# The 64 leftover channels of a gated scan, with the core's own tokens laid in two halves on both groups of 64 rows

## The chip, the cores and the metric

The kernel runs on the 8 cores of one Trainium2 chip; every core computes 512 of the 4 x 1024 tokens and none talks to another. The time of an execution is the device time, in microseconds (us), of the slowest core. Three runs of the kernel before gave 59.16, 59.10 and 58.92 us (median 59.1).

## The reference, cut to what matters

The first layer works on 192 inner channels (DIM is 128). The core that has the second half of a sequence needs the sum over the first half too, since the cumulative sum runs over the whole sequence.

```python
xz = einsum('bld,ed->ble', x, W_in)
x_inner, z = split(xz, 2, axis=-1)                 # 192 channels each
x_conv = silu(conv1d(x_inner, conv_w, width 3, padding 1) + conv_b)
dt = softplus(x_conv @ dt_w.T + dt_b)
A_exp = exp(A * dt)
y = cumsum(x_conv * dt * A_exp, axis=1) * A_exp    # over the tokens of a sequence
y = (y + x_conv * Dp) * silu(z)
x1 = layernorm(x + y @ W_out.T)
out = layernorm(x1 + ffn(x1))                      # 8 experts, top 2, and a shared one
```

## The kernel before, in words

Channels lie on the 128 partitions and tokens on the columns. The 192 channels make two tiles: "a" with 128 channels and "c" with 64. Each core computes its own 512 tokens and, for the sum that comes in from the left, the 512 tokens before them ("front"; where a core has the first half of a sequence, a factor `keep` of 0 drops that sum). So there are three units of 128 partitions by 512 columns. AF is tile a of the front tokens, AO is tile a of the own tokens, and C is tile c of both: rows 0 to 63 hold the front tokens and rows 64 to 127 the own ones.

**The order of the work** is written out by hand, engine by engine, and semaphores hold the engines together. Each engine runs its list in order. TensorE's list is:

- input projections into `psA`, `psC` (L239, L249), the columns that the convolution needs from outside a tile (`halo`, L255 to L257), and z into `psZA` and `psZC` (L239 as well, `project`);
- the step products for dt (`step_from`, L268; `steps_from_c`, L275; `steps_to_c`, L285). L275 contracts over 64 rows and L285 writes 64 rows; each goes as two pairs, one instruction of a pair on either half of the array;
- `fold_gate` (L306) and `fold_out` (L311), the product of the input with `center` (L322), and the products that put the skip part into the output sums (`project_skip`), all of width 136;
- `keep_warm` (L236), which multiplies a tile of zeros by itself, 128 by 128: it has 1 after the skip products, 7 behind a wait for all of dt, 10 behind a wait for the front term, then `project_y(0)`, 3 more, `project_y(1)` and 8 more;
- the transposes of x1 (L344), and the experts of the second layer.

`project_out_part` (L316) is one of the output products: 128 tokens of tile a or c against the folded `W_out`. Skip and y each need 8 (4 chunks of tokens, 2 tiles). For tile c it contracts over all 128 rows, of which rows 0 to 63 are zeros in the weights and in the data. A float32 product is two instructions on TensorE, and the profile counts it as two.

ScalarE evaluates the convolution's middle tap (L479), silu (L486, L490), softplus (L494) and exp (`decay`, L498), and splits weights for the second layer (L502 and L506). VectorE adds the outer taps (L623), makes the skip part (`gate_skip`, L704), the terms (`weigh_dt`, L654; `weigh_decay`, L660 and L666), the front sums (`keep_front_a`, `keep_front_c`, L670 and L674), the scans in four pieces of 256 columns (`cumulate`, L687) and the products that give y, 2 x 256 columns each (`gate`, L696). GpSimd builds constants, makes `decayed_z` (L933) and splits weights. Behind `project_y(1)` come the statistics of x1 (L710, L716), its inverse deviation (ScalarE, L526 and L528), the normalization (L722), the transposes, the high and low parts of x1 (L515, L728) and the first expert (L369).

Of the kernel before, what the change touches and what calls it, by code (L numbers as in the profile page):

```python
# [25 lines left out]
P = 128  # L26
T = 512
# [14 lines left out]
def build(nc, lead_1, lead_2, w_z, w_dt, w_out_gate, w13, w2, b2, out):  # L42
# [10 lines left out]
    IN_ZC, IN_ZA = slice(0, P), slice(P, 2 * P)  # L53
# [3 lines left out]
    with ExitStack() as ctx:  # L57
# [11 lines left out]
        wz_sb = sb("wz_sb", [P, 2 * P])  # L69
# [27 lines left out]
        sz = sb("sz", [P, 2, T])  # L97
# [3 lines left out]
        total = sb("total", [P, 2])  # L101
        front = sb("front", [P, 2])
        skip = sb("skip", [P, 2, T])
        decayed_z = sb("decayed_z", [P, 2, T])
        y = sb("y", [P, 2, T])
# [29 lines left out]
        own_sums = psD[:, 1:3]  # L135
        ps_dt = (psDF, psDC, psDO)
        ps_halo = psDC[:, 0:4]
# [20 lines left out]
        idle_cleared, gaps_cleared, pick_built = sem("idle_cleared"), sem("gaps_cleared"), sem("pick_built")  # L158
# [8 lines left out]
        decayed = [sem(f"decayed{u}") for u in UNITS]  # L167
        dt_weighed = [sem(f"dt_weighed{u}") for u in UNITS]
        term_ready = [sem(f"term_ready{u}") for u in UNITS]
        front_ready, summed = ([sem(f"{n}_{tile}") for tile in "ac"] for n in ("front_ready", "summed"))  # L170
        y_ready = sem("y_ready")
# [27 lines left out]
        FRONT_C, OWN_C = slice(0, CR), slice(CR, P)  # L199
        own_rows = (slice(0, P), OWN_C)  # L200
        own_unit = (AO, C)
# [24 lines left out]
        def _(pe):  # L226
# [14 lines left out]
            def project_x():  # L241

                pe.wait_ge(lead_loaded[0], 16)
                project(psA[:, 0:T], win_a, x_front).then_inc(projected, 1)
                pe.wait_ge(lead_loaded[1], 16)
                for n in range(2):
                    at = slice(n * HALF, (n + 1) * HALF)
                    for rows, x in ((FRONT_C, x_front), (OWN_C, x_own)):
                        last = pe.matmul(psC[rows, at], win_c, x[:, at], start=(n == 0), stop=(n == 1))  # L249
                last.then_inc(projected, 1)  # L250

            def halo():

                left, right = X_F + T, X_O + T
                pe.matmul(ps_halo[FRONT_C, 0:2], win_c, lead[:, X_F:X_F + T + 2:T + 1], start=True, stop=True)  # L255
                pe.matmul(ps_halo[OWN_C, 0:2], win_c, lead[:, left:right + 1:right - left], start=True, stop=True)
                pe.matmul(ps_halo[:, 2:4], win_a, lead[:, X_O:X_O + T + 1:T],  # L257
                          start=True, stop=True).then_inc(halo_projected, 1)
# [11 lines left out]
            def steps_from_c():  # L270

                for n in range(2):
                    at = slice(n * HALF, (n + 1) * HALF)
                    for rows, dst, first in ((FRONT_C, psDF, False), (OWN_C, psDO, True)):
                        last = pe.matmul(dst[:, at], wdt_sb[rows, DT_CA], xconv[rows, C, at],  # L275
                                         start=(first and n == 0), stop=(n == 1 and not first))
                        if n == 1 and not first:
                            last.then_inc(dt_multiplied, 1)

            def steps_to_c():  # L280

                for n in range(2):
                    at = slice(n * HALF, (n + 1) * HALF)
                    for rows, u in ((FRONT_C, AF), (OWN_C, AO)):
                        last = pe.matmul(psDC[rows, at], wdt_sb[:, DT_AC], xconv[:, u, at], start=False, stop=(n == 1))  # L285
                last.then_inc(dt_multiplied, 1)

            def project_steps():
# [26 lines left out]
            def project_out_part(t, src, c, start, stop):  # L315
                return pe.matmul(ps_out[c // 2][:, c % 2], src[:, t, c * P:(c + 1) * P], wout[:, t],  # L316
                                 start=start, stop=stop)
# [7 lines left out]
            def project_skip():  # L325
                pe.wait_ge(fold_copied, 2)
                pe.wait_ge(skip_ready, 2)
                for c in range(NCH):
                    for t in range(2):
                        project_out_part(t, skip, c, start=False, stop=False)  # L330

            def project_y(i):
                pe.wait_ge(y_ready, i + 1)
                for c in (2 * i, 2 * i + 1):
                    project_out_part(0, y, c, start=False, stop=False)
                for c in (2 * i, 2 * i + 1):
                    last = project_out_part(1, y, c, start=False, stop=(c % 2 == 1))
# [93 lines left out]
            keep_warm(psC, 7)  # L431
            pe.wait_ge(term_ready[AF], 1)
            keep_warm(psC, 10)
# [39 lines left out]
        def _(act):  # L473
# [14 lines left out]
            def silu_z(t):  # L488
                act.wait_ge(z_projected, t + 1)
                act.activation(sz[own_rows[t], t], (psZA, psZC)[t][own_rows[t]], ACT.Silu).then_inc(z_silu_done, 1)  # L490
# [5 lines left out]
            def decay(u):  # L496
                act.wait_ge(dt_done, u + 1)
                act.activation(ae[:, u], dt[:, u], ACT.Exp, scale=const(u, AC)).then_inc(decayed[u], 1)  # L498

# [73 lines left out]
            decay(C)  # L573
            decay(AF)
            decay(AO)
            high_w13(2)
# [35 lines left out]
        def _(dve):  # L612
            psum_A = psA[:]

            def clear():
                dve.memset(idle[:], 0.0).then_inc(idle_cleared, 1)  # L616

                dve.memset(sz[0:CR, 1], 0.0)
                dve.memset(front[0:CR, 1:2], 0.0).then_inc(gaps_cleared, 1)

# [5 lines left out]
            def taps_front():  # L626
# [6 lines left out]
                tap(AF, slice(T - 1, T), ps_halo[:, 2:3], W2)  # L633

            def taps_c():
                dve.wait_ge(middle_done, 2)
                tap(C, slice(1, T), psC[:, 0:T - 1], W0)
                dve.wait_ge(convolved, 4)
                tap(C, slice(0, T - 1), psC[:, 1:T], W2)
                dve.wait_ge(convolved, 5)  # L640
                tap(C, slice(0, 1), ps_halo[:, 0:1], W0)
                tap(C, slice(T - 1, T), ps_halo[:, 1:2], W2)

            def taps_own():
# [4 lines left out]
                tap(AO, slice(T - 1, T), ps_halo[:, 3:4], W2)  # L649
# [6 lines left out]
            def weigh_decay(u):  # L656

                dve.wait_ge(dt_weighed[u], 1)
                dve.wait_ge(decayed[u], 1)
                dve.scalar_tensor_tensor(out=ps_dt[u], in0=ps_dt[u], scalar=1.0, in1=ae[:, u], op0=ALU.mult,  # L660
                                         op1=ALU.mult, accum_out=total[:, u:u + 1]).then_inc(term_ready[u], 1)

            def weigh_decay_own():
                dve.wait_ge(dt_weighed[AO], 1)
                dve.wait_ge(decayed[AO], 1)
                dve.tensor_tensor(ps_dt[AO], ps_dt[AO], ae[:, AO], ALU.mult).then_inc(term_ready[AO], 1)  # L666

            def keep_front_a():
                dve.wait_ge(term_ready[AF], 1)
                dve.tensor_scalar(front[:, 0:1], total[:, AF:AF + 1], keep, None, ALU.mult).then_inc(front_ready[0], 1)  # L670

            def keep_front_c():
                dve.wait_ge(term_ready[C], 1)
                dve.tensor_scalar(front[OWN_C, 1:2], total[0:CR, C:C + 1], keep[0:CR], None,  # L674
                                  ALU.mult).then_inc(front_ready[1], 1)

            def half(i):
                return slice(i * HALF, (i + 1) * HALF)

            def cumulate(t, i):  # L680

                dve.wait_ge(term_ready[own_unit[t]], 1)
                dve.wait_ge(front_ready[t], 1)
                if i == 1:
                    dve.wait_ge(summed[t], 1)
                first = own_sums[:, t, HALF - 1:HALF] if i else front[:, t:t + 1]
                dve.tensor_tensor_scan(own_sums[:, t, half(i)], own_sums[:, t, half(i)],  # L687
                                       zeros[:, 0:1].broadcast_to([P, HALF]), first,
                                       ALU.add, ALU.add).then_inc(summed[t], 1)

            def gate(i):

                dve.wait_ge(summed[0], i + 1)
                dve.wait_ge(summed[1], i + 1)
                dve.wait_ge(decayed_z_ready, 2)
                dve.tensor_tensor(y[:, :, half(i)], own_sums[:, :, half(i)], decayed_z[:, :, half(i)],  # L696
                                  ALU.mult).then_inc(y_ready, 1)

            def gate_skip(t):

                u = own_unit[t]
                dve.wait_ge(silu_done, u + 1)
                dve.wait_ge(z_silu_done, t + 1)
                dve.scalar_tensor_tensor(out=skip[:, t], in0=xconv[:, u], scalar=const(u, DP),  # L704
                                         in1=sz[:, t], op0=ALU.mult, op1=ALU.mult).then_inc(skip_ready, 1)
# [134 lines left out]
            dve.wait_ge(gaps_cleared, 1)  # L840
            gate_skip(1)
            gate_skip(0)
# [199 lines left out]
```

## Time and profile before

| what | value |
|---|---|
| three runs | 59.16, 59.10, 58.92 us (median 59.1) |
| the profiled execution, its own time | 58.93 us |
| its span, slowest core (7) | 57.2 us |
| spans of the 8 cores | 56.1 to 57.2 us |
| TensorE, matmul | 51.2 us busy (90%), 308 instructions |
| TensorE, weight load | 41.0 us (72%) |
| VectorE | 40.7 us (71%), 103 instructions |
| ScalarE | 33.5 us (59%), 56 instructions |
| GpSimd | 23.7 us (42%), 34 instructions |
| chain that ended last | PE 88%, VectorE 5%, issue 1% |

The span runs from the first to the last instruction on the slowest core; the time reported for the execution is 1.7 us longer. PE is TensorE, PEld its weight loads, DVE VectorE, ACT ScalarE, POOL GpSimd. The ends of matmuls are modelled, their starts are recorded.

### The profile page before, as it was taken

How to read it: one execution, taken by the hardware profiler on the slowest of the kernel's cores; microseconds unless marked ns; L12 is line 12 of the kernel's file. 1: busy time of each engine (PE TensorE's matmuls, PEld its weight loads, DVE VectorE, ACT ScalarE, POOL GpSimd, SP SyncE). 2: the span in 40 equal slices, each digit the busy share in tenths (PEclk: the TensorE clock that was granted, in tenths of full speed). 3: DMA queues.
4: the chain of work that ended last, by engine and by line, in shares of the span. 5: the costliest groups of instructions: out<-in, count | busy, mean ns of one | idle time of the engine just before them, and what ended most of it. 6: DMA issues, size and time to landing. Idle time of an engine off the chain costs nothing.

```text
span 57.2 us, 919 instructions; the slowest of 8 cores (56.1 to 57.2 us)
## 1 busy us (share of the span) xinstructions
PE 51.2 (90%) x308; PEld 41.0 (72%) x308; DVE 40.7 (71%) x103; ACT 33.5 (59%) x56; POOL 23.7 (42%) x34
## 2 busy tenths in 40 slices
PE   2999999999999999999999999999999999996000
PEld 2994364354499999999969788887889989992000
DVE  3000469999267499996988898576899699928940
ACT  4400366979999995003348979627993767930600
POOL 6898000790000499999940000002955566200000
PEclk9999999999999999999999999999999999999975
DMA  0599989883000000000000000000000000000033
GB/s 0 122 297 207 222 261 278 289 298 117 0 0 0 11 0 0 0 0 6 0 0 0 0 0 0 0 0 0 11 0 0 0 6 0 0 0 0 0 91 93
DMA packets 1988, 3.30 MB, mean 58 GB/s; under 512 B 192, under 2 KB 1216, under 8 KB 1984
## 3 DMA queue, kind: packets, MB, share of 16 engines
q1 hardware_dynamic: 1984, 3.25, 19.8%
q8 instruction: 2, 0.03, 0.3%
q14 instruction: 2, 0.02, 0.1%
HBM read 2.99 MB, written 0.26 MB: 57 GB/s over the span
## 4 chain that ended last, share of the span: by engine, by line
PE 88%; DVE 5%; issue 1%; DVEq 1%
PE psC L236 10%; PE psD L236 10%; PE psD L268 5%; PE psD L231 5%; PE psD L229 5%; PE psD L230 5%; PE psA L239 5%; PE psZA L316 4%; PE psA L316 3%; PE psC L249 2%; PE psC L229 2%; PE psC L230 2%; PE psC L231 2%; PE psD L275 2%; PE psD L285 2%; DVE o_tm L830 2%
## 5 line engine op out<-in xcount | busy, mean ns | idle before, releaser
L967 POOL TENSOR_TENSOR h_l<-conv,h_h 128x512 fp32r<-128x512 f32 x2 | 2.6, 1300 | 10.4 <-ACT h_h L556 10.4
L236 PE MATMUL psD<-idle 128*128 128x128 f32 x32 | 5.7, 353 | 1.1 <-DVE idle L616 1.1
L236 PE MATMUL psC<-idle 128*128 128x128 f32 x50 | 6.3, 276 | 0.0
L236 PEld LDWEIGHTS psD<-idle 128*128 128x128 f32 x32 | 5.4, 261 | 1.1 <-DVE idle L616 1.1
L549 ACT ACTIVATE s_act<-psD,lead 128x512 f32<-128x512 f32 x8 | 5.4, 687 | 1.0 <-PE psD L231 0.5
L236 PEld LDWEIGHTS psC<-idle 128*128 128x128 f32 x50 | 5.9, 192 | 0.0
L933 POOL TENSOR_TENSOR decayed_z<-ae,sz 128x512 f32<-128x512 f32 x2 | 2.5, 1276 | 6.3 <-ACT ae L498 6.3
L479 ACT ACTIVATE conv<-psA,lead 128x512 f32<-128x512 f32 x2 | 1.5, 770 | 4.6 <-PE psA L239 4.6
L623 DVE SCALAR_TENSOR_TENSOR conv<-psA,lead,conv 128x511 f32<-128x511 f32 (+1 forms) x4 | 3.0, 747 | 1.2 <-ACT conv L479 1.1
L526 ACT ACTIVATE log_var<-mv,eps 128x2 f32<-128x2 f32 x2 | 0.6, 296 | 5.3 <-DVE mv L716 5.3
L835 DVE CAST pick_r<-pick 128x1024 fp32r<-128x1024 f32 x1 | 0.7, 694 | 4.2 <-POOL pick L925 4.2
L951 POOL TENSOR_TENSOR w_l<-w_raw,w_h 128x768 fp32r<-128x768 f32 x2 | 3.6, 1816 | 0.0
L967 POOL TENSOR_TENSOR h_l<-term,h_h 128x512 fp32r<-128x512 f32 x2 | 2.6, 1305 | 1.9 <-ACT h_h L556 1.9
L268 PE MATMUL psD<-xconv,wdt_sb 128*128 128x512 f32 x6 | 3.3, 627 | 0.0
L239 PE MATMUL psA<-lead 128*128 128x512 f32 x4 | 3.0, 848 | 0.0
L654 DVE TENSOR_TENSOR psD<-dt,xconv 128x512 f32<-128x512 f32 x3 | 2.0, 698 | 1.4 <-ACT dt L494 1.4
L229 PE MATMUL psD<-x1h,w_h 128*128 128x512 f32 x7 | 2.8, 406 | 0.0
L556 ACT ACTIVATE h_h<-conv 128x512 fp32r<-128x512 f32 x3 | 1.9, 628 | 1.5 <-DVE conv L804 1.5
L230 PE MATMUL psD<-x1h,w_l 128*128 128x512 f32 x7 | 2.8, 396 | 0.0
L231 PE MATMUL psD<-x1l,w_h 128*128 128x512 f32 x7 | 2.8, 395 | 0.0
L937 POOL CAST w_h<-w_raw 128x768 fp32r<-128x768 f32 x1 | 0.8, 823 | 4.5 <-DMA w_raw<-w_dram 4.5
L556 ACT ACTIVATE h_h<-term 128x512 fp32r<-128x512 f32 x3 | 1.9, 629 | 1.3 <-DVE term L804 1.3
(210 smaller groups left out, 158.6 us busy)
## 6 DMA issues: line engine op xcount, KB each, us to landing
w_raw<-w_dram SPq DMA_DIRECT2D x3, 384.0 KB, 9.4
w_raw<-w_dram SPq DMA_DIRECT2D x1, 576.0 KB, 8.9
lead<-lead_dram SPq DMA_DIRECT2D x1, 352.0 KB, 3.5
lead<-lead_dram SPq DMA_DIRECT2D x1, 288.5 KB, 4.2
out_dram<-o_tm SPq DMA_DIRECT2D x2, 128.0 KB, 1.8
wdt_sb<-w_dt_dram SPq DMA_DIRECT2D x1, 224.0 KB, 5.0
wout_gate<-w_out_gate_dram SPq DMA_DIRECT2D x1, 132.0 KB, 6.2
wz_sb<-w_z_dram SPq DMA_DIRECT2D x1, 128.0 KB, 4.0
```

The source lines that it names most:

```text
L229: pe.matmul(dst, wh, mh, start=start, stop=False)
L230: pe.matmul(dst, wl, mh, start=False, stop=False)
L231: return pe.matmul(dst, wh, ml, start=False, stop=stop)
L236: pe.matmul(dst[:, 0:P], idle[:], idle[:], start=True, stop=True)
L239: return pe.matmul(dst, weights, x, start=True, stop=True)
L268: return pe.matmul(dst, wdt_sb[:, cols], xconv[:, u], start=start, stop=stop)
L316: return pe.matmul(ps_out[c // 2][:, c % 2], src[:, t, c * P:(c + 1) * P], wout[:, t], start=start, stop=stop)
L549: act.activation(s_act[:, k % 2], ps_g[k], ACT.Silu, bias=b13[:, 0, k:k + 1]).then_inc(g_silu_done, 1)
L556: act.activation(h_h[:, k], h[k], ACT.Copy).then_inc(hidden_high[k], 1)
L623: dve.scalar_tensor_tensor(out=conv[:, u, at], in0=src, scalar=const(u, w), in1=conv[:, u, at], op0=ALU.mult, op1=ALU.add).then_inc(convol ...
L951: pool.tensor_tensor(group(w13_l, g), group(w13_raw, g), group(w13_h, g).bitcast(F32), ALU.subtract).then_inc(w13_low, 1)
L967: pool.tensor_tensor(h_l[:, k], h[k], h_h[:, k].bitcast(F32), ALU.subtract).then_inc(hidden_low[k], 1)
```

## The change

The c tile is laid out anew. Row group r (0 to 63, 64 to 127) now holds half r of the tokens, and column half n holds the front tokens (n = 0) or the own ones (n = 1). The own tokens of tile c are so 128 rows by 256 columns, not 64 rows by 512. What is computed on them alone (z, silu of z, the skip part, `decayed_z`, the scan, y) has 256 columns, without rows of zeros. The output products of tile c contract over 64 rows. The scan of the second half of the tokens (rows 64 to 127) must start from the total of the first half: a product of the three partial totals with two matrices of ones (`pair`, `shift`), which GpSimd builds, gives every row its starting value, and ScalarE copies it to `carry`.

TensorE, cut to its core:

```diff
-                project(psZC[:], wz_sb[:, IN_ZC], x_own).then_inc(z_projected, 1)
+                for r in range(2):
+                    last = project(psZC[ROWS[r], 0:HALF], wz_sb[:, IN_ZC], x_own[:, HALVES[r]])
+                last.then_inc(z_projected, 1)
...
+            def steps_from_c(r):
+                for dst, n, rows in ((psDF, 0, r), (psDO, 1, 1 - r)):
+                    last = pe.matmul(dst[:, HALVES[rows]], wdt_sb[ROWS[rows], DT_CA], xconv[ROWS[rows], C, HALVES[n]],
+                                     start=(n == 1 and r == 0), stop=(n == 0 and r == 1))
+                    if r == 0:
+                        last.then_inc(from_c_half, 1)
+                    elif n == 0:
+                        last.then_inc(dt_multiplied, 1)
...
                 pe.wait_ge(silu_done, 2)
-                steps_from_c()
+                steps_from_c(0)
                 pe.wait_ge(convolved, 10)
                 step_from(psDC, DT_CC, C, start=True)
+                pe.wait_ge(from_c_half, 2)
+                steps_from_c(1)
                 pe.wait_ge(silu_done, 3)
                 steps_to_c()
...
+            def project_out_a(src, c):
+                return pe.matmul(ps_out[c // 2][:, c % 2], src[:, c * P:(c + 1) * P], wout[:, 0], start=False, stop=False)
+            def project_out_c(src, c, stop):
+                rows = ROWS[c // 2]
+                return pe.matmul(ps_out[c // 2][:, c % 2], src[rows, c % 2 * P:(c % 2 + 1) * P], wout[rows, 1],
+                                 start=False, stop=stop)
...
                 for c in range(NCH):
-                    for t in range(2):
-                        project_out_part(t, skip, c, start=False, stop=False)
+                    project_out_a(skip_a, c)
+                for c in (0, 2, 1, 3):
+                    project_out_c(skip_c, c, stop=False)
+            def combine_totals():
+                pe.wait_ge(combine_built, 1)
+                pe.wait_ge(term_ready[C], 2)
+                pe.matmul(ps_carry, pair[:], total[:, 1:2], start=True, stop=False)
+                pe.matmul(ps_carry, shift[:], total[:, 2:3], start=False, stop=True).then_inc(carry_ready, 1)
             def project_y(i):
-                pe.wait_ge(y_ready, i + 1)
+                pe.wait_ge(y_ready_a, i + 1)
                 for c in (2 * i, 2 * i + 1):
-                    project_out_part(0, y, c, start=False, stop=False)
+                    project_out_a(y_a, c)
+                pe.wait_ge(y_ready_c, 1)
                 for c in (2 * i, 2 * i + 1):
-                    last = project_out_part(1, y, c, start=False, stop=(c % 2 == 1))
+                    last = project_out_c(y_c, c, stop=(c % 2 == 1))
...
             pe.wait_ge(dt_done, 3)
-            keep_warm(psC, 7)
+            keep_warm(psC, 5)
+            combine_totals()
+            keep_warm(psC, 3)
             pe.wait_ge(term_ready[AF], 1)
-            keep_warm(psC, 10)
+            keep_warm(psC, 8)
             project_y(0)
```

`halo` has five products in the place of three, four of them on 64 rows. The two outer taps of tile c work on 2 x 255 columns in one instruction, and its two edge taps on 2 columns each. On the other engines:

```diff
-            decay(C)
+            decay_c(0)
+            decay_c(1)
             decay(AF)
             decay(AO)
+            copy_carry()
             high_w13(2)
...
-            weigh_decay(C)
-            keep_front_c()
-            weigh_decay(AF)
-            keep_front_a()
+            weigh_decay_c(0)
+            weigh_decay_c(1)
+            weigh_decay_front()
             weigh_decay_own()
-            cumulate(1, 0)
-            cumulate(0, 0)
-            gate(0)
-            cumulate(1, 1)
-            cumulate(0, 1)
-            gate(1)
+            cumulate_a(0)
+            cumulate_c()
+            gate_a(0)
+            gate_c()
+            cumulate_a(1)
+            gate_a(1)
...
             build_constants()
+            build_combine()
             split_w13_first()
-            pool.wait_ge(gaps_cleared, 1)
-            decay_z(1)
-            decay_z(0)
+            decay_z_c()
+            decay_z_a()
```

`decay_c(n)` and `weigh_decay_c(n)` are the old ones on 256 columns; `weigh_decay_c(n)` and `weigh_decay_front` take `keep` as their scalar where the front tokens are meant, in the place of `keep_front_a` and `keep_front_c`. `cumulate_c` waits for `carried`, the copy of the starting values on ScalarE, which waits for `combine_totals`. GpSimd clears two more tiles of 128 by 128 ahead of the constants and draws four more diagonals in `build_combine`. VectorE's two clearing instructions of the unused rows are gone. The DMA of the z weights is 96 KB in the place of 128 KB, and the folded output weights of tile c stand twice, once for each group of rows.

## Rows read from the trace of the kernel before

**Rows 1.** Span and granted TensorE clock of the slowest core.
```profile
core 7: 57.2 us, clock 0.980
```
**Rows 2.** Chain of waits, core 7, in order of time: start us, us, what.
```profile
11.76 1.11 PE psD L275 x8
...
13.93 1.01 PE psD L285 x8
...
18.50 0.99 PE psA L316 x8
19.50 0.93 PE psZA L316 x8
20.43 4.02 PE psC L236 x36
24.44 0.93 PE psA L316 x8
25.37 0.67 PE psC L236 x6
26.04 1.14 PE psZA L316 x8
27.18 1.78 PE psD L236 x16
```
**Rows 3.** Timeline of VectorE and ScalarE, core 7: start, us, engine, line, operation, tiles.
```profile
12.38 0.21 DVE L623 SCALAR_TENSOR_TENSOR conv<-psD,lead,conv 128x1 f32<-128x1 f32 x1
12.63 0.63 ACT L486 ACTIVATE xconv<-conv 128x512 f32<-128x512 f32 x1 [0.32 <-DVE conv L623]
17.81 0.43 DVE L738 COPY wout<-psZC 128x272 f32<-128x272 f32 x1
18.46 1.95 ACT L498 ACTIVATE ae<-dt,lead 128x512 f32<-128x512 f32 x3
21.77 1.39 DVE L687 TENSOR_TENSOR_SCAN psD<-psD,front,zeros 128x256 f32<-128x256 f32 x2
23.19 0.69 DVE L696 TENSOR_TENSOR y<-psD,decayed_z 128x512 f32<-128x512 f32 x1
25.24 0.69 DVE L696 TENSOR_TENSOR y<-psD,decayed_z 128x512 f32<-128x512 f32 x1
26.65 0.30 ACT L526 ACTIVATE log_var<-mv,eps 128x2 f32<-128x2 f32 x1 [4.48 <-DVE mv L716]
26.97 0.20 ACT L528 ACTIVATE rstd<-log_var 128x2 f32<-128x2 f32 x1
29.63 0.42 DVE L728 TENSOR_TENSOR x1l<-psC,x1h 128x256 fp32r<-128x256 f32 x1
```
**Rows 4.** TensorE's matmuls in windows of 0.1 us, core 7: each row's start.
```profile
12.49 0.38 PE L275 MATMUL psD<-xconv,wdt_sb 64*128 64x256 f32 x2
12.80 0.70 PE L268 MATMUL psD<-xconv,wdt_sb 128*128 128x512 f32 x1
13.34 0.59 PE L268 MATMUL psD<-xconv,wdt_sb 128*128 128x512 f32 x1
13.86 0.44 PE L285 MATMUL psD<-xconv,wdt_sb 128*64 128x256 f32 x2
14.56 0.39 PE L285 MATMUL psD<-xconv,wdt_sb 128*64 128x256 f32 x2
14.88 0.70 PE L268 MATMUL psD<-xconv,wdt_sb 128*128 128x512 f32 x1
15.41 0.59 PE L268 MATMUL psD<-xconv,wdt_sb 128*128 128x512 f32 x1
```
**Rows 5.** TensorE's weight loads around the halo products, core 7.
```profile
7.83 0.30 PEld L257 LDWEIGHTS psD<-lead 128*128 128x128 f32 x2
8.05 0.30 PEld L239 LDWEIGHTS psA<-lead 128*128 128x128 f32 x2
```

More of the change, by code:

```diff
@@ L100, in build @@
         term = sb("term", [P, 3, T])
[L101 to L105, printed above, removed]
+        total, carry = sb("total", [P, 3]), sb("carry", [P, 1])
+        pair, shift = sb("pair", [P, P]), sb("shift", [P, P])
+        skip_a, skip_c = sb("skip_a", [P, T]), sb("skip_c", [P, HALF])
+        decayed_z_a, decayed_z_c = sb("decayed_z_a", [P, T]), sb("decayed_z_c", [P, HALF])
+        y_a, y_c = sb("y_a", [P, T]), sb("y_c", [P, HALF])
         eps = sb("eps", [P, 1])
@@ L245, in project_x @@
                 pe.wait_ge(lead_loaded[1], 16)
[L246 to L249, printed above, removed]
+                for n, x in enumerate((x_front, x_own)):
+                    for r in range(2):
+                        last = pe.matmul(psC[ROWS[r], HALVES[n]], win_c, x[:, HALVES[r]], start=(n == 0), stop=(n == 1))
                 last.then_inc(projected, 1)
             def halo():
[L254 to L257, printed above, removed]
+                across = X_O - X_F - 1
+                lefts = (lead[:, X_F:X_F + T + 1:T], lead[:, X_F + HALF:X_F + HALF + across + 1:across])
+                rights = (lead[:, X_F + HALF + 1:X_F + HALF + across + 2:across],
+                          lead[:, X_F + T + 1:X_F + T + across + 2:across])
+                for at, x in ((slice(0, 2), lefts), (slice(2, 4), rights)):
+                    for r in range(2):
+                        pe.matmul(ps_halo[ROWS[r], at], win_c, x[r], start=True, stop=True)
+                pe.matmul(ps_halo[:, 4:6], win_a, lead[:, X_O:X_O + T + 1:T],
                           start=True, stop=True).then_inc(halo_projected, 1)
@@ L264, in project_own @@
                 project(psZA[:], wz_sb[:, IN_ZA], x_own).then_inc(z_projected, 1)
-                project(psZC[:], wz_sb[:, IN_ZC], x_own).then_inc(z_projected, 1)
+                for r in range(2):
+                    last = project(psZC[ROWS[r], 0:HALF], wz_sb[:, IN_ZC], x_own[:, HALVES[r]])
+                last.then_inc(z_projected, 1)
             def step_from(dst, cols, u, start=False, stop=False):
                 return pe.matmul(dst, wdt_sb[:, cols], xconv[:, u], start=start, stop=stop)
[L270 to L278, printed above, removed]
+            def steps_from_c(r):
[6 more added lines that the diff above has]
+                        last.then_inc(dt_multiplied, 1)
             def steps_to_c():
[L282 to L285, printed above, removed]
+                for n, u in enumerate((AF, AO)):
+                    for r in range(2):
+                        last = pe.matmul(psDC[ROWS[r], HALVES[n]], wdt_sb[:, DT_AC], xconv[:, u, HALVES[r]],
+                                         start=False, stop=(n == 1))
                 last.then_inc(dt_multiplied, 1)
@@ L498, in decay, with decay_c, copy_carry @@
                 act.activation(ae[:, u], dt[:, u], ACT.Exp, scale=const(u, AC)).then_inc(decayed[u], 1)
+            def decay_c(n):
+                act.wait_ge(dt_done, C + 1)
+                act.activation(ae[:, C, HALVES[n]], dt[:, C, HALVES[n]], ACT.Exp, scale=const(C, AC)).then_inc(decayed[C], 1)
+            def copy_carry():
+                act.wait_ge(carry_ready, 1)
+                act.activation(carry[:], ps_carry, ACT.Copy).then_inc(carried, 1)
             def high_w13(g):
@@ L648, in taps_own @@
                 tap(AO, slice(0, T - 1), psum_A[:, T + 1:2 * T], W2)
-                tap(AO, slice(T - 1, T), ps_halo[:, 3:4], W2)
+                tap(AO, slice(T - 1, T), ps_halo[:, 5:6], W2)
             def weigh_dt(u):
@@ L677, in half @@
[L677 to L683, printed above, removed]
-                if i == 1:
[L685 to L689, printed above, removed]
@@ L691, in gate @@
-            def gate(i):
-                dve.wait_ge(summed[0], i + 1)
-                dve.wait_ge(summed[1], i + 1)
-                dve.wait_ge(decayed_z_ready, 2)
[L696 to L705, printed above, removed]
+                dve.tensor_tensor(psDO, psDO, ae[:, AO], ALU.mult).then_inc(term_ready[AO], 1)
@@ new lines, in cumulate, with cumulate_a @@
+            def cumulate(sums, first, done):
+                dve.tensor_tensor_scan(sums, sums, zeros[:, 0:1].broadcast_to([P, HALF]), first,
+                                       ALU.add, ALU.add).then_inc(done, 1)
+            def cumulate_a(i):
+                dve.wait_ge(term_ready[AO], 1)
+                dve.wait_ge(term_ready[AF], 1)
+                if i == 1:
+                    dve.wait_ge(summed_a, 1)
+                cumulate(psDO[:, HALVES[i]], psDO[:, HALF - 1:HALF] if i else total[:, 0:1], summed_a)
@@ L839, in _ @@
             taps_own()
-            dve.wait_ge(gaps_cleared, 1)
-            gate_skip(1)
-            gate_skip(0)
+            gate_skip_c()
+            gate_skip_a()
             weigh_dt(AF)
@@ L910, in build_constants @@
                 pool.memset(comb[:], 0.0)
+                pool.memset(pair[:], 0.0)
+                pool.memset(shift[:], 0.0)
                 pool.memset(eps[:], EPS)
```

119 lines of the change are left out of this document (79 added, 40 removed).

## The prediction

> **What bounds the kernel now.** I read three views in this order: the spans of the cores, the chain of waits, and the timeline between 7 and 30 us. The spans of the cores differ by 1.1 us, and core 7 is the slowest with 57.2 [rows 1]. In the chain of waits the reader is to see that from 11.76 us to 28.96 us every piece is TensorE's, one starting where the other ends [rows 2]. Behind that it stays so until 51 us (PE is 88% of the chain on the page). So VectorE, whose work the change halves in part, doesn't set the end by itself. The timeline says how near it is. The first y is ready at 23.19 + 0.69 = 23.88 us and the second at 25.24 + 0.69 = 25.93 us [rows 3]. TensorE comes to the first product with y at 24.44 and to the second at 26.04 [rows 2]. The first comes 0.5 us after its data, and 0.2 us of the second group is a wait, since it takes 1.14 where the same eight instructions took 0.93 [rows 2]. TensorE arrives when it does because its list is full: 36 instructions of keep_warm take 4.02 us whatever VectorE does, 0.112 us each. What the change is worth is therefore read from TensorE's list, from its last meeting with another engine to the end of the second group of y products. That meeting is the last tap at 12.38 + 0.21 = 12.59 us [rows 3], for which L268 waits.
>
> **Ahead of that meeting** nothing moves by my reading. The taps keep their count and, but for a column, their size. Halo gets two more products; four more instructions at 0.11 us (the spacing below) are 0.44 us at most, about 0.15 if the pairs go side by side. The z product of tile c goes as one pair of 256 columns, as half of L285's 1.01 us [rows 2], so it gives back 0.86 - 0.5 = 0.36 us. Both lie before a stretch that is paced by the taps. If the cover were gone, their price would be -0.2 to +0.1 us. GpSimd's new constants lie before 10 us, where it sits idle for 4.5 us waiting for the expert weights (the page's group L937). The z DMA is 32 KB smaller; I count nothing.
>
> **The part changed on TensorE, step by step.**
>
> 1. steps_from_c. One pair stays before the meeting, one goes behind L268, where it is no longer hidden by the wait for the taps. L285 shows what a pair costs on half tiles: four steps start within 14.56 - 13.86 = 0.70 us, of which a step in the middle takes some 0.213 us, the first so 0.27, and after the last step 14.88 - 14.56 = 0.32 us pass until L268 starts [rows 4]. A pair is two steps: 0.27 + 0.32 = 0.59 us. Against it, L268 started at 12.80 because L275's last step had started at 12.49 [rows 4]; with one pair before it it can start as soon as the tap is seen, 12.59 + 0.05, so -0.16. Net +0.43 us. Bounds: +0.27 (0.43 of streaming alone) to +0.59.
>
> 2. What a visit to half tiles costs. From L268's second instruction at 13.34 to L268 at 14.88 there are 1.54 us; streaming is 0.43 (as from 15.41 to 15.84, the start of L306) and 4 x 0.213 = 0.85, so 0.26 us are lost. Then 14.88 to 15.41 is 0.53 for an instruction that takes 0.43, 0.10 more. Together 0.36 us for a visit, there and back [rows 4]. The two products of L275 and L285 are not the same shape as the new ones (136 columns and not 256), so the bounds are 0 and 0.5.
>
> 3. Skip. Before, eight products took 0.99 + 0.93 [rows 2], of which 0.06 is a wait for the folded weights, copied at 17.81 + 0.43 = 18.24 [rows 3]; sixteen instructions of 0.116. After, four full ones (0.93) and four on 64 rows in the order 0, 2, 1, 3, so as two pairs that can go side by side: 4 steps of 0.113 = 0.45, plus a visit, 0.36. That is 1.74 against 1.92: -0.18 us. Bounds: -0.54 (no visit cost) to +0.4 (no overlap, visit 0.5).
>
> 4. combine_totals. Four instructions with one moving column. They are short, but each has a load of 128 columns before it. L257 shows it: two loads from 7.83 to the next at 8.05, 0.11 us each [rows 5]. 4 x 0.11 = +0.44 us. Bounds: +0.1 to +0.6. The Trainium skill (TensorEngine Tiling (Array Packing), Performance Considerations, Instruction Overhead) puts a matmul's overhead at about 60 cycles, one moving column costing as much as 60; by it the four would be an estimated 0.1 us and the whole sum 0.34 us less. The loads in the row are why I don't follow it.
>
> 5. keep_warm: 17 where 18 were, 2 x 0.112 = -0.22 us.
>
> 6. The first y group. Two full products, then two on rows 0 to 63, both in the same half of the array: nothing goes side by side, so no time is saved, and a visit is added. +0.36 us, bounds 0 and +0.5.
>
> 7. The second y group. It has the way into the half tiles, 0.18 us (half a visit), and loses the wait of 0.2 us if y is there in time: 0. Bounds: -0.2 to +0.3.
>
> 8. The way back falls into the 16 instructions of keep_warm behind it. These end at 28.96, just when the first transposes are wanted, so 0.05 of its 0.18 us should show. Bounds 0 and +0.15.
>
> Sum: 0.43 - 0.18 + 0.44 - 0.22 + 0.36 + 0 + 0.05 = **+0.88 us**.
>
> **Does VectorE come in time?** Exp of tile c goes in two halves of some 0.4 us in the place of one of 0.65 (three took 1.95 [rows 3]), so VectorE starts 0.25 us sooner. Its two small front products go, its weighing of tile c gets an instruction more. The first scan of tile a ends near 22.3 us. Then the scan of tile c waits for the carry. TensorE finishes the skip products at 20.43 + 0.43 - 0.18 = 20.68, runs 12 instructions of keep_warm (1.34) and the four of combine (0.44): 22.46, with its latency 22.6. The copy on ScalarE takes 0.2, as L528 does on two columns [rows 3], so 22.85. On ScalarE three weight splits queue behind the copy and move from 20.3 to about 22.9; they take 1.8 us and nobody needs ScalarE until 26.65 [rows 3], so they cost nothing. Behind the scan of c on VectorE queue both halves of a's y. Scan 0.70 (two took 1.39), two gates of 256 columns at 0.42, scan 0.70, gate 0.42 [rows 3]: first y complete at 24.4, second at 25.5. TensorE comes at 20.68 + 34 x 0.112 + 0.44 = 24.9 and at 26.9. Both in time, the first by 0.5 us, so the 0.4 us that VectorE gains at its end are not used. From there on everything moves with the end of the second y group, since statistics, deviation, normalization and transposes hang on it and TensorE's list is full behind them.
>
> The profiled execution took 58.93 us: 58.93 + 0.88 = 59.8. The median of the runs is 0.17 above it, so for the median **59.95 us**.
>
> **The rivals.**
>
> *The half tiles are as good as they look (faster).* No visit costs anything and pairs go at twice the rate. Steps 1 to 8 at these ends: +0.27 - 0.54 + 0.24 (the second load of a pair hidden) - 0.22 + 0 - 0.2 + 0 = -0.45; VectorE would then be done at 25.4 and TensorE come at 25.8, so it holds. 59.1 - 0.45 = 58.65 us. For it: L275's eight instructions took hardly more than half of what they would one by one. Against it: the gaps at 13.86, 14.88 and 15.41 [rows 4], where no engine was being waited for, as silu had ended at 12.63 + 0.63 = 13.26 [rows 3]. The skill's page on tiling has both sides: its Theoretical Speedup lists up to 2x for a side of 64 or less, and its Key Properties say that a change of the tiling mode drains the engine. The gaps speak for the second. It decides in the other direction from about 0.15 us a visit.
>
> *The small pairs don't overlap (slower still).* With 136 columns a step is 0.113 us, near the 0.11 us of a load, so the loads may serialize what streaming would not. Skip is then 0.45 us longer: 60.4 us. For it: the spacing of loads [rows 5]. Against: the two row groups have loads of their own in L275.
>
> *The carry becomes the bound.* If the way over TensorE, ScalarE and back takes over 0.5 us longer than I add up, the first y products wait, and 59.95 grows by what exceeds it; at 1 us 60.45. For it: four engines' handovers at 0.05 each that I only estimated. Against: the 0.5 us of slack.
>
> *A middle case:* visits cost half of what L285 shows, and the combine 0.2: 0.88 - 0.18 x 2.5 - 0.24 = +0.2, 59.3 us, no change that can be told.
>
> **How the numbers follow.** My forecast 0.55 (of it 0.04 falls within the bound of no change), faster rival 0.15, no overlap 0.12, carry 0.08, middle case 0.10. A measurement here can tell about 0.5%, 0.3 us, from no change. Slower: 0.51 + 0.12 + 0.08 = 0.71; same 0.14; faster 0.15. The forecast's own range is 59.5 to 60.4 (steps 2, 3 and 4 by about half their bounds). To hold 8 in 10, it reaches from 58.85, into the upper part of the faster case, to 60.6.
>
> **What would show it.** In the trace after: L275's second pair behind L268 with some 0.5 us; a gap of 0.1 us or more at the start of every group on 64 rows and behind it; the skip products 1.7 us long; four short instructions at 0.11 us each near 22 us; the first y group 1.3 us in the place of 0.93; VectorE's last gate done a microsecond before TensorE takes it. If the groups on 64 rows begin without a gap, the prediction is wrong. If TensorE is seen waiting for y, its reason is.

## The result and the profile after

The changed kernel takes 60.44 us (median of 4 runs, 60.22 to 60.69) where the kernel before takes 59.06 (4 runs). The ratio is 1.024, with a 95% interval from 1.019 to 1.030: slower, by 1.38 us. The forecast was slower by 0.88 us, 59.95. One of the ten runs of experiment 7 took 64.32 us, with the cores of one half of the chip slower than the others, a state that no other run here was in; it is left out.

The profiled execution after took 60.69 us, with a span of 58.5 us. Its slowest core, 5, saw the same head as core 7 before: the last tap starts at 12.38 us in both [rows 3]. So the two chains can be laid side by side. The pair is a fair one: the first expert starts 1.14 us later on it, and 1.18 us later in the mean of the eight cores. Chain of waits of the changed kernel, core 5: start us, us, what.

```profile
12.38 0.22 DVE conv L655
...
12.64 1.12 PE psD L275 x2
13.77 0.63 PE psD L280 x4
14.40 1.01 PE psD L291 x8
15.41 1.05 PE psD L275 x2
...
18.97 0.47 PE psA L325 x4
19.44 0.46 PE psZA L325 x4
19.90 0.31 PE psA L329
...
20.57 1.53 PE psC L238 x12
22.10 0.12 PE psZC L350 x2
22.22 0.22 PE psZC L351 x2
22.44 2.56 PE psC L238 x22
25.00 0.47 PE psA L325 x4
25.47 0.66 PE psA L329 x4
26.13 0.86 PE psC L238 x6
26.99 0.47 PE psZA L325 x4
27.46 0.66 PE psZA L329 x4
28.12 1.98 PE psD L238 x16
30.10 0.23 PE psC L366 x2
...
30.35 0.39 ACT x1h L548
...
30.88 0.36 PE psD L391
```

The reader is to see two things. TensorE's list fills this stretch as before, with no wait for VectorE in it. And what stands behind the output products on 64 rows (L329) takes longer than it should: 12 instructions of keep_warm take 1.53 us and not 12 x 0.112 = 1.34, six take 0.86 and not 0.67, sixteen 1.98 and not 1.78 [rows 2].

The starts of single products show both sides of the new layout. Timeline of TensorE in windows of 0.1 us, core 5: two skip products of tile c, then the edges of the first y group of tile c.

```profile
19.83 0.38 PE L329 MATMUL psA<-wout,skip_c 64*128 64x136 f32 x1
19.84 0.38 PE L329 MATMUL psZA<-wout,skip_c 64*128 64x136 f32 x1
...
25.19 0.28 PE L325 MATMUL psA<-wout,y_a 128*128 128x136 f32 x1
25.40 0.38 PE L329 MATMUL psA<-wout,y_c 64*128 64x136 f32 x1
...
25.85 0.28 PE L329 MATMUL psA<-wout,y_c 64*128 64x136 f32 x1
26.06 0.38 PE L238 MATMUL psC<-idle 128*128 128x128 f32 x1
```

The two skip products, one on either group of 64 rows, start together. The y products stand one behind the other, and at either edge of their group 0.21 us pass from start to start, and 0.22 more pass to the group's second start (25.62), where the steps behind it are 0.11 to 0.12 (25.73, 25.85).

The second y group ends at 28.12, where it ended at 27.18 before [rows 2]. The first expert starts at 30.88, where it started at 29.74: 1.14 us later. From there to the end of the expert stage both kernels take the same, 21.45 us (VectorE's final sum starts at 51.19 before and 52.33 after). VectorE in the changed kernel, timeline, core 5:

```profile
22.75 0.76 DVE L717 TENSOR_TENSOR_SCAN psD<-psD,carry,zeros 128x256 f32<-128x256 f32 x1 [0.41 <-ACT carry L531]
23.74 0.41 DVE L745 TENSOR_TENSOR y_c<-psD,decayed_z_c 128x256 f32<-128x256 f32 x1
24.86 0.42 DVE L738 TENSOR_TENSOR y_a<-psD,decayed_z_a 128x256 f32<-128x256 f32 x1
```

Y for the first group is complete at 23.74 + 0.41 = 24.15 and for the second at 25.28, 0.65 us sooner than before [rows 3]. TensorE takes them up at 25.00 and 26.99. What VectorE gained isn't used.

### The profile page after: what moved, and what is told of

It is laid out like the page before. It is cut to its first block, busy times and chain, and to the rows that moved or that the text cites. A ratio compares the mean times of both kernels' runs of the same rounds, so it can differ in the third digit from the quotient of the medians.

```text
span 58.5 us, 948 instructions; the slowest of 8 cores (57.4 to 58.5 us)
## 1 busy us (share of the span) xinstructions
PE 52.0 (89%) x316; PEld 40.8 (70%) x316; DVE 39.4 (67%) x101; ACT 33.5 (57%) x58; POOL 24.9 (43%) x40
## 4 chain that ended last, share of the span: by engine, by line
PE 77%; DVE 12%; issue 3%; ACT 2%; DVEq 1%; ACTq 0%
PE psC L238 10%; PE psD L238 10%; PE psD L233 5%; PE psD L231 5%; PE psD L232 5%; DVE conv L655 4%; PE psD L275 4%; DVE conv L673 3%; PE psA L241 3%; PE psA L329 2%; PE psC L231 2%; PE psC L233 2%; PE psC L232 2%; PE psD L291 2%; DVE o_tm L882 2%
## 5 line engine op out<-in xcount | busy, mean ns | idle before, releaser
L238 PE MATMUL psD<-idle 128*128 128x128 f32 x32 | 5.8, 356 | 1.1 <-DVE idle L651 1.1
L238 PE MATMUL psC<-idle 128*128 128x128 f32 x48 | 6.5, 283 | 0.0
L238 PEld LDWEIGHTS psD<-idle 128*128 128x128 f32 x32 | 5.3, 261 | 1.2 <-DVE idle L651 1.1
L238 PEld LDWEIGHTS psC<-idle 128*128 128x128 f32 x48 | 5.8, 192 | 0.3
L275 PE MATMUL psD<-xconv,wdt_sb 128*128 128x512 f32 x6 | 3.4, 644 | 0.2 <-DVE conv L655 0.2
L998 POOL TENSOR_TENSOR decayed_z_c<-ae,sz_c 128x256 f32<-128x256 f32 x1 | 0.7, 732 | 6.2 <-ACT ae L527 6.2
L510 ACT ACTIVATE xconv<-conv 128x512 f32<-128x512 f32 x3 | 1.9, 630 | 1.2 <-DVE conv L655 1.2
```

The costliest lines, as they stand in the source:

```text
L238: pe.matmul(dst[:, 0:P], idle[:], idle[:], start=True, stop=True)
L275: return pe.matmul(dst, wdt_sb[:, cols], xconv[:, u], start=start, stop=stop)
```

## The experiments

Times are medians. The kernel before was run beside each, at 59.09 to 59.11 us. Differences against the changed kernel are taken from 60.44, and where they are small the chain of waits decides, counted from the start of L275 behind the last tap (12.64 in the changed kernel), since the head differs by up to 0.8 us from core to core (11.82 to 12.64 in the changed kernel's profiled execution).

The theory: TensorE's list is full and sets the end, and the change made it longer. The rival: VectorE, waiting for the carry, sets it.

**1. Four products of keep_warm fewer.**

```diff
             pe.wait_ge(term_ready[AF], 1)
-            keep_warm(psC, 8)
+            keep_warm(psC, 4)
             project_y(0)
```

> The changed kernel with 4 instead of 8 products of keep_warm behind the wait for the front term, nothing else. If TensorE's full list sets the end: 8 instructions x 0.112 us = 0.89 us less. In the changed kernel the first y group starts at 24.84 us; it would start at 23.95, and y of tile c is there at 24.15, so its tile a products run first and no wait is left. The second group would start at 25.94, behind the last gate at 25.27. Expected: first expert (L391) 0.8 to 0.9 us earlier, ratio to the changed kernel's time about 0.985. If VectorE and its wait for the carry set the end: no change, the groups start where they did.

Measured: 59.60 us, 0.84 less than the changed kernel; ratio to before 1.008 (1.006 to 1.011). Its chain has `22.04 1.67 PE psC L238 x14` and goes on into the y products without a wait; from L275 to the first expert it takes 17.38 us in the place of 18.24. The rival falls.

**2. Y of tile c on all 128 rows.** `wout_c` is a new tile of zeros, [128, 2, 136], into which the weights are copied; the edit is cut to its core.

```diff
+            def project_out_wide(src, c, stop):
+                return pe.matmul(ps_out[c // 2][:, c % 2], src[:, c % 2 * P:(c % 2 + 1) * P], wout_c[:, c // 2],
+                                 start=False, stop=stop)
...
+                pe.wait_ge(wide_copied, 2)
...
-                    last = project_out_c(y_c, c, stop=(c % 2 == 1))
+                    last = project_out_wide(y_c, c, stop=(c % 2 == 1))
...
+                for r in range(2):
+                    dve.tensor_copy(wout_c[ROWS[r], r], ps_fold[ROWS[r], 1]).then_inc(wide_copied, 1)
```

> The changed kernel with the y products of tile c contracted over all 128 rows, against weights whose other 64 rows are zeros (two more small copies on VectorE); the skip products stay on 64 rows. If going to half tiles and back costs about 0.3 to 0.36 us per visit where nothing runs side by side: the first y group back from 1.22 to 0.93 us, the keep_warm behind it from 0.77 to 0.67, the second group from 1.22 to 0.93 and the 16 instructions behind it from 1.88 to 1.79, in all 0.7 to 0.8 us less. If the visits cost nothing, or if the carry and VectorE set the end: within 0.1 us of the changed kernel.

Measured: 59.71 us, 0.73 less. Its chain of waits, core 6, with L275 (there L277) also at 12.64:

```profile
25.00 0.47 PE psA L327 x4
25.47 0.46 PE psA L335 x4
25.93 0.67 PE psC L240 x6
...
27.53 1.78 PE psD L240 x16
...
30.09 0.36 PE psD L398
```

The first y group starts at 25.00 in both. Then the same products, on twice the rows, take 0.46 in the place of 0.66, and the keep_warm behind them 0.67 in the place of 0.86. A visit to half tiles costs 0.2 us on the way in and 0.19 to 0.20 on the way out. The chain is shorter by 30.88 - 30.09 = 0.79 us, two visits. This is the largest part of what the change lost. The Trainium skill (TensorEngine Tiling (Array Packing), Tiling Modes, Key Properties) says that a change of the tiling mode drains TensorE; the trace agrees, with these 0.2 us each way.

**3. The second pair of steps_from_c back ahead of the wait for the taps.**

```diff
                 steps_from_c(0)
-                pe.wait_ge(convolved, 10)
-                step_from(psDC, DT_CC, C, start=True)
                 pe.wait_ge(from_c_half, 2)
                 steps_from_c(1)
+                pe.wait_ge(convolved, 10)
+                step_from(psDC, DT_CC, C, start=True)
```

> The changed kernel with the second pair of steps_from_c ahead of the L275 product that waits for the taps, behind a wait for the first pair. If the pair's place behind the taps costs its 0.63 us: L275 starts 0.3 to 0.4 us later (the second pair has to wait for the end of the first), 0.63 us fall away behind it, net 0.2 to 0.35 us less. If VectorE sets the end: no change.

Measured: 60.43 us, no change: a miss for my expectation. Chain of waits, core 5 (last tap at 12.38 as above):

```profile
11.86 0.68 PE psD L280 x4
...
12.59 0.70 PE psD L280 x4
13.29 1.05 PE psD L275 x2
14.35 1.01 PE psD L291 x8
15.36 1.06 PE psD L275 x2
```

The second pair, which waits for the first by a semaphore, starts at 12.59, 0.80 us behind the first's start at 11.79. In the kernel before, where the pairs follow each other without a semaphore, the second starts 0.54 us behind the first (11.74 and 12.28). So in the timeline L275 starts at 13.22 and not at 12.64, 0.58 us later where I had expected 0.3 to 0.4, and L291 starts only 0.05 us sooner than in the changed kernel. With the semaphore between the pairs, the price of this step is nearly the same wherever the second pair stands.

**4. The carry earlier, TensorE's instructions the same.**

```diff
             keep_warm(psC, 1)
             pe.wait_ge(dt_done, 3)
-            keep_warm(psC, 5)
             combine_totals()
-            keep_warm(psC, 3)
+            keep_warm(psC, 8)
```

> The changed kernel with combine_totals moved ahead of 5 products of keep_warm (1, combine, 8, 8 in the place of 1, 5, combine, 3, 8). TensorE has the same instructions. If its list sets the end: time unchanged within 0.1 us, while VectorE's wait of 0.41 us for the carry goes and its last gate ends some 0.4 us sooner, at about 24.9 us. If the carry is what bounds the kernel: 0.4 us less.

Measured: 60.67 us (60.55 to 60.82), 0.23 more where I expected 0.1 at most, though the range overlaps with the changed kernel's. The chain puts the difference ahead of the edit: from L275 to the first expert it takes 18.24 us in both kernels (12.99 to 31.23 here), and the profiled core had its head 0.35 us later. Timeline of VectorE, core 4, where L275 started at 12.99 (0.35 us later than above):

```profile
22.60 0.73 DVE L716 TENSOR_TENSOR_SCAN psD<-psD,carry,zeros 128x256 f32<-128x256 f32 x1
24.68 0.42 DVE L737 TENSOR_TENSOR y_a<-psD,decayed_z_a 128x256 f32<-128x256 f32 x1
```

VectorE's wait for the carry is gone, and its last gate ends at 25.10 - 0.35 = 24.75, 0.5 us sooner. TensorE takes the first y 25.36 - 12.99 = 12.37 us behind the start of L275, as in the changed kernel (25.00 - 12.64 = 12.36). The carry costs the path nothing but its products.

**5. Two more narrow products.**

```diff
+                for stop in (False, True):
+                    pe.matmul(psZC[:, T - 2:T - 1], pair[:], total[:, 1:2], start=not stop, stop=stop)
                 pe.matmul(ps_carry, pair[:], total[:, 1:2], start=True, stop=False)
```

> The changed kernel with two more products of one moving column beside combine_totals (four more instructions, into a column that nobody reads). If each such instruction costs the 0.11 us of its load of 128 columns: 0.36 to 0.45 us more between the keep_warm ahead and the one behind (0.36 in the changed kernel, 0.72 to 0.8 here) and as much at the end, ratio to the changed kernel 1.007. If a narrow product is as cheap as its one column and some fixed 25 ns: 0.1 us more.

Measured: 61.07 us, 0.63 more (a ratio of 1.010, where I expected 1.007). Chain of waits, core 4, L275 at 12.93. It says how much of it is the products:

```profile
22.39 0.34 PE psZC L351 x4
22.73 0.22 PE psZC L352 x2
22.96 0.22 PE psZC L353 x2
23.18 2.56 PE psC L238 x22
```

0.78 us where the changed kernel has 0.12 + 0.22 = 0.34: four instructions add 0.44, 0.11 each, the spacing of loads of 128 columns [rows 5]. The y group starts 25.74 - 12.93 = 12.81 us behind the start of L275, 0.45 later. The other 0.2 us of the time isn't in this stretch; the profiled core had its head 0.29 us later. The Trainium skill (TensorEngine Tiling (Array Packing), Performance Considerations, Instruction Overhead) puts a matmul's overhead at about 60 cycles; at the granted clock of 1.00 in this stretch, the 2.4 GHz level, an estimated 0.1 us for four, a quarter of the 0.44 measured. Here the measurement decides.

**6. A version with the losses on TensorE taken out.** Y as in experiment 2, the combination right behind the skip products, 12 and 1 products of keep_warm ahead of the y groups.

```diff
             project_skip()
-            keep_warm(psC, 1)
             pe.wait_ge(dt_done, 3)
-            keep_warm(psC, 5)
             combine_totals()
-            keep_warm(psC, 3)
             pe.wait_ge(term_ready[AF], 1)
-            keep_warm(psC, 8)
+            keep_warm(psC, 12)
             project_y(0)
-            keep_warm(psC, 3)
+            keep_warm(psC, 1)
             project_y(1)
```

> The changed kernel with y of tile c contracted over 128 rows, combine_totals right behind the skip products, and 12 and 1 products of keep_warm ahead of the two y groups in the place of 17 and 3. If TensorE's list was the bound and VectorE is next: the last gate ends near 24.75 us (in the changed kernel's clock of the trace, L275 at 12.64), the second y group starts at 24.8 and ends near 25.75 in the place of 28.12, and the kernel takes 2.2 to 2.4 us less than the changed one, about 58.1 us, ratio to before 0.98 to 0.985. If the carry and VectorE were the bound all along, cutting keep_warm gains nothing over the run with fewer of them, 59.6.

Measured: 58.31 us, 2.13 less than the changed kernel and so a little short of the 2.2 to 2.4 expected; ratio to before 0.985 (0.981 to 0.990). Chain of waits, core 1, L275 at 12.89:

```profile
20.82 0.31 PE psZC L356 x2
21.13 0.22 PE psZC L357 x2
21.35 2.85 PE psC L240 x24
24.20 0.47 PE psA L327 x4
...
25.36 0.47 PE psZA L327 x4
...
26.28 1.78 PE psD L240 x16
```

The second y group ends at 26.28 - 0.25 = 26.03 on the changed kernel's scale, 2.1 us sooner than there and 1.15 sooner than before. VectorE's last gate ends at 25.00 and TensorE takes it at 25.36, so TensorE's list is still the bound by a third of a microsecond. Once the list is cut, the new layout does bring what VectorE gained.

**7. The same cut in the kernel before.**

```diff
-            keep_warm(psC, 10)
+            keep_warm(psC, 8)
             project_y(0)
-            keep_warm(psC, 3)
+            keep_warm(psC, 2)
             project_y(1)
```

> The kernel before with 8 and 2 products of keep_warm in the place of 10 and 3 (0.67 us of TensorE). There the last gate, at 25.93 us, stands just ahead of the second y group, so if both engines were balanced: 0.1 to 0.2 us less at most, ratio 0.997 to 1.0. If TensorE alone set the end in the kernel before too: 0.67 us less, 0.989.

Measured: 59.09 us (nine runs), ratio 0.999 (0.997 to 1.002). Its timeline of TensorE, core 6:

```profile
25.96 0.61 PE L316 MATMUL psZA<-wout,y 128*128 128x136 f32 x3 [0.40 <-DVE y L696]
```

TensorE comes sooner and waits 0.40 us for the last gate. The second group starts at 25.96, as in the kernel before, whose core 7 has:

```profile
25.98 1.19 PE L316 MATMUL psZA<-wout,y 128*128 128x136 f32 x8
```

Its last gate ends at 25.93 [rows 3], 0.05 us ahead of that start, and the distance is 0.05 to 0.06 us on all eight cores. So the second y group of the kernel before was released by VectorE, with TensorE there some 0.1 to 0.2 us sooner: the two were balanced, and only a change that shortened both would have shown.

**8. The skip products of tile c on 128 rows too,** on top of experiment 2 (`project_out_c` replaced by the product with `wout_c` there as well).

> The run with y of tile c on 128 rows, and the skip products of tile c on 128 rows too, so that no output product is on half tiles. If two pairs side by side save more than the visit costs (0.67 us and some 0.1 for the way back, against 0.93): 0.15 to 0.2 us more than that run. If the visit eats all of the gain: the same within 0.05 us.

Measured: 59.83 us, 0.12 more than experiment 2, with ranges that overlap; I had expected 0.15 to 0.2. In the chain the first y group starts at 25.07 and not at 25.00 (L275 at 12.64 in both). Four products in two pairs side by side on half tiles gain 0.07 us against four full ones: the overlap is real, and the visit eats most of it.

**The time outside the span.** Up to here 1.14 us of the 1.38 is explained. In all runs I compared the time with the span of its slowest core. The medians are 1.79 us in the kernel before (1.76 to 1.85 in 11 runs) and 1.76 in experiment 7, but 2.14 in the changed kernel and 2.02 to 2.18 in every experiment made from it. The spans themselves went from 57.3 to 58.3 us (medians). Four runs looked for the cause.

**9. The kernel before with the added constants on GpSimd** (two `memset` and the four `affine_select` of `build_combine`, with their semaphores and waits).

> The kernel before with the changed kernel's work on GpSimd added (two clears of 128 by 128 and the four diagonals of build_combine, whose results nobody reads). The time that lies outside the slowest core's span was 1.79 us in the kernel before and 2.02 to 2.18 in every kernel of the changed family. If the added constants on GpSimd bring those 0.3 us: about 2.1 us here and a ratio of 1.005. If not: 1.8 us and a ratio of 1.000.

Measured: 59.29 us, ratio 1.004 (1.002 to 1.006). The span is the same (57.3), and 2.08 us lie outside it (1.94 to 2.18 in 10 runs), against 1.80 (1.73 to 1.85 in 19 runs of before).

**10. The z weights as wide as before,** in the changed kernel.

```diff
-    IN_ZC, IN_ZA = slice(0, CR), slice(CR, CR + P)
+    IN_ZC, IN_ZA = slice(CR, P), slice(P, 2 * P)
```

> The changed kernel with the z weights loaded as the kernel before did, 256 columns (128 KB) and not 192 (96 KB), the first 64 of them zeros that nobody reads. If the 0.3 us outside the span come from that transfer: 1.8 us there, time 0.3 us less than the changed kernel's 60.44. If not: 2.1 us outside, time unchanged within 0.1.

Measured: 60.51 us, 2.07 outside. Not the transfer.

**11. Five semaphores more in the kernel before.**

```diff
+        spare = [sem(f"spare{n}") for n in range(5)]
```

> The kernel before with five semaphores declared that nobody uses; the changed kernel has three more than the kernel before. If the number of semaphores brings the 0.3 us outside the span: 2.1 us there, ratio 1.005. If not: 1.8 us and 1.000.

Measured: 59.14 us, 1.80 outside. Not the semaphores.

**12. The version of experiment 6 without the extra constants.** One diagonal in a tile of 256 columns gives the identity and its two shifts.

```diff
-        ident = sb("ident", [P, P])
-        pair, shift = sb("pair", [P, P]), sb("shift", [P, P])
+        ident_wide = sb("ident_wide", [P, 2 * P])
+        ident = ident_wide[:, CR:CR + P]
...
-                pe.matmul(ps_carry, pair[:], total[:, 1:2], start=True, stop=False)
-                pe.matmul(ps_carry, shift[:], total[:, 2:3], start=False, stop=True).then_inc(carry_ready, 1)
+                for n, at in enumerate((CR, 0, P)):
+                    pe.matmul(ps_carry, ident_wide[:, at:at + P], total[:, 1:2], start=(n == 0), stop=False)
+                pe.matmul(ps_carry, ident_wide[:, 0:P], total[:, 2:3], start=False, stop=True).then_inc(carry_ready, 1)
```

> The kernel of the run e6_best without the changed kernel's extra constants on GpSimd: one tile of zeros with a diagonal, 256 columns wide, serves as the identity and, shifted by 64 columns either way, for the combination of the totals, which takes four products and not two (0.44 us more of TensorE; keep_warm has 10 products and not 12 there). GpSimd has no more instructions than in the kernel before. If the extra constants brought the 0.28 us outside the span: 1.8 us there, span as in e6_best (56.15 us), together about 58.0 us and a ratio of 0.981. If they didn't: 2.1 us outside and the 58.3 us of e6_best.

Measured: 58.00 us (57.81 to 58.10), ratio 0.981 (0.978 to 0.984), 1.80 us outside the span (1.76 to 1.81), GpSimd with 34 instructions as in the kernel before. The 0.3 us go with the added constants, taken away here and put in alone in experiment 9. By what way some GpSimd instructions, all done by 7.7 us in experiment 9, lengthen the time outside the span stays open: their number, the length of the program and the extra wait of the engine on itself weren't told apart.

## Why the prediction came out as it did

The direction and the bound held: TensorE's list sets the end of the stretch, VectorE is early and the carry hidden. The size fell short by 0.5 us (0.88 forecast, 1.38 measured). 60.44 us lies inside the wide range up to 60.6, but just above the forecast's own range of 59.5 to 60.4, and next to the numbers of two rivals (60.4 and 60.45) that the experiments rule out; the number alone would have pointed to the wrong cause. Step by step, from the chains:

| step | forecast | measured | from |
|---|---|---|---|
| 1 steps_from_c | +0.43 | +0.47 | fold_gate starts 16.47, before 16.00 |
| 3 skip | -0.18 | -0.14 | 1.60 + 0.19 behind it, before 1.93 |
| 4 combine | +0.44 | +0.44 | 0.34, and 0.10 in the 22 instructions behind it |
| 5 keep_warm | -0.22 | -0.22 | 2 instructions of 0.112 |
| 6 first y group | +0.36 | +0.39 | 1.13 + 0.86, before 0.93 + 0.67 |
| 7 second y group | 0 | -0.01 | 1.13, before 1.14 |
| 8 the way back | +0.05 | +0.20 | first expert 2.76 us behind the group, before 2.56 |
| outside the chain | 0 | +0.24 | 1.38 less 1.14 |

The last line is a remainder, and an approximate one: the chains compare one core of each kernel in one execution, the 1.38 us are medians. In medians of all runs the span grew by 1.0 us (57.3 to 58.3) and the time outside it by 0.35 (1.79 to 2.14).

Two terms were mis-sized. Step 8: I took keep_warm's end to be just in time for the transposes and let most of the way back fall into slack. There was none. In the kernel before, ScalarE's copy of the first transposes reads

```profile
29.21 0.38 ACT L515 ACTIVATE x1h<-psC 128x256 fp32r<-128x256 f32 x1 [0.66 <-PE psC L344]
```

It ends at 29.59. From the end of that copy to the first expert the changed kernel's chain has 0.14 us (30.74 to 30.88); so the copy would have let the expert start at 29.73, and it started at 29.74. In the changed kernel the sixteen instructions take 1.98 us, the first transposes come at 30.10 in the chain, the copy hangs on them, and all of the 0.2 us reaches the expert: the chain shows `ACT x1h L548` where before it had none. Experiment 2 gives these 0.2 us back.

The other is GpSimd's new constants, which the prediction put at nothing because they "lie before 10 us, where it sits idle for 4.5 us waiting for the expert weights". Within the span that holds, as experiment 9 leaves the span at 57.3 us. Outside it they cost 0.28 us. I looked only at the span.

Two readings held in their number and not in their reason. Step 1 says that the second pair costs what it does because it is "no longer hidden by the wait for the taps". Experiment 3 put it back ahead of the L275 that waits for the taps and gained 0.05 us: with a semaphore between the pairs the wait couldn't have hidden it, so the good match of step 1 (0.43 and 0.47) is partly luck. And the chain of the kernel before, in which "every piece is TensorE's", hid that the second y group starts 0.05 us behind VectorE's last gate. The forecast didn't suffer, since the change made TensorE later; taking work from TensorE alone would have gained nothing, as experiment 7 shows. The forecast itself has a slip of 0.03 us: 58.93 + 0.88 + 0.17 is 59.98 and not 59.95.

Of the rivals, "half tiles as good as they look" fell with experiment 2, "small pairs don't overlap" with experiment 8, where the pairs still come out 0.07 us ahead of full products, and "the carry becomes the bound" with experiment 4. The middle case falls with experiments 2 and 5, which measured the visit and the combination at their full price. The cost of a visit, read as 0.36 us from products of 256 columns, is 0.39 to 0.40 for those of 136, so it is nearly the same at these two sizes.

## What to carry to other kernels

Halving the rows of a product saved TensorE nothing here unless its partner on the other rows ran beside it, and each change between full and half tiles cost 0.2 us. Four products of 136 columns, as two pairs, gained 0.07 us in all; from that I estimate that fewer than four such products are better padded with zeros. Where an engine's list has been filled by hand to keep it busy, a saving elsewhere shows only after the filling is cut: the same layout of tile c, with its y products padded, went from 1.024 to 0.981 of the time before. Compare when data is ready with when the engine takes it; the chain alone can hide that two engines are balanced. Compare times and spans of many runs, too; work that was hidden in the span here still cost 0.28 us outside it.

## What the runs showed of the hardware that I had not expected

- A second pair of products on 64 rows that waits by a semaphore for the first started 0.80 us behind the start of the first (experiment 3); without the semaphore it is 0.54 in the kernel before.
- A float32 product with one moving column costs 0.22 us (two instructions of 0.11), as much as keep_warm's product with 128 moving columns (2 x 0.112).
- Six more instructions that write constants on GpSimd, with their semaphore waits, lengthened the time outside the span from 1.80 to 2.08 us, and spread it (1.94 to 2.18 against 1.73 to 1.85), without moving the span.
